# Key expansions split over three engines, and x of three batches read in one transfer

## What was changed

Of a tile's four expansions VectorE made two and GpSimd two. Now VectorE makes the first, ScalarE the second and GpSimd the other two as before. ScalarE's share is one activation (a copy scaled by the mask), placed behind the exponentials of the tile's first unit. A new semaphore `kd_act` counts it, and each place that waited for two from VectorE waits for one from each. Apart from that, x of batches 1 to 3 comes in one transfer of 1536 KB with one semaphore, where it came in three of 512 KB with a semaphore each.

```diff
-        d_x = [sem(f"d_x{i}") for i in range(B)]
+        d_x = [sem("d_x_first"), sem("d_x_rest")]
...
-            for b in range(1, B):
-                sp.dma_start(x[:, b * T:(b + 1) * T, :], xv[b]).then_inc(d_x[b], 16)
+            sp.dma_start(x[:, T:NT, :].rearrange("p (b t) d -> p b t d", t=T), xv[1:B].rearrange("b p t d -> p b t d"))\
+              .then_inc(d_x[1], 16)
...
                 if b and s == 0:
-                    act.wait_ge(kd_dve, 2 * T * b)
+                    act.wait_ge(kd_dve, T * b)
+                    act.wait_ge(kd_act, T * b)
                     act.wait_ge(kd_pool, 2 * T * b)
...
+            def expand_k(tt):
+                b, t = tt // T, tt % T
+                act.wait_ge(stack_k, b * C8 + C8)
+                if tt >= KD:
+                    act.wait_ge(st_ps, 4 * (tt - KD) + 4)
+                act.activation(kd[0:ROWS, tt % KD, :, :, 1, :],
+                               ks[0:ROWS, :, t * P:(t + 1) * P].rearrange("p c (b s) -> p c b s", b=2), ACT.Copy,
+                               scale=const(cst, "headmask")[0:ROWS, 1:2]).then_inc(kd_act, 1)
...
             act.wait_ge(c_ones, 6)
+            expand_k(0)
             for u in range(-4, UNITS):
                 tt, g = u // 4, u % 4
                 if u >= 0:
                     exp_unit(u)
+                if g == 0 and tt + 2 < NT:
+                    expand_k(tt + 2)
...
+                dve.wait_ge(d_x[n], 16)
                 for i in batches:
-                    dve.wait_ge(d_x[i], 16)
                     for t in range(i * T, (i + 1) * T):
                         dve.bn_stats(st6[:, t, :], x[:, t, :]).then_inc(c_stats, 1)
...
-                for i in (0, 1):
+                for i in (0,):
                     dve.tensor_scalar(kd[0:ROWS, tt % KD, :, :, i, :],
...
-                    pe.wait_ge(kd_dve, 2 * tt + 2)
+                    pe.wait_ge(kd_dve, tt + 1)
+                    pe.wait_ge(kd_act, tt + 1)
                     pe.wait_ge(kd_pool, 2 * tt + 2)
```

More of the change, by code:

```diff
@@ L272, in attention_a @@
             "at_s at_sub at_e at_p at_t at_pt at_o at_red").split()]
-        (kd_dve, kd_pool, s_ps, smax, nmh_ready, nm_t, nm_row, st_ps, exps, vd_ready, pv, ol_ready) = [
+        (kd_dve, kd_pool, kd_act, s_ps, smax, nmh_ready, nm_t, nm_row, st_ps, exps, vd_ready, pv, ol_ready) = [
             sem(n) for n in (
-                "kd_dve kd_pool s_ps smax nmh_ready nm_t nm_row st_ps exps vd_ready pv ol_ready").split()]
+                "kd_dve kd_pool kd_act s_ps smax nmh_ready nm_t nm_row st_ps exps vd_ready pv ol_ready").split()]
         ol_out = [sem("ol_out_even"), sem("ol_out_odd")]
@@ L355, in _ @@
                 if tt == 13:
-                    sp.wait_ge(kd_dve, 2 * NT)
+                    sp.wait_ge(kd_dve, NT)
+                    sp.wait_ge(kd_act, NT)
                     sp.wait_ge(kd_pool, 2 * NT)
```

## The program it belongs to

```python
x = x + _L0_attn_a_ref(_layernorm(x, axis=-1), ...)
...
qb = q.reshape(B, H, Nb, S, DH)      # S = 64 rows in a block, DH = 8
kb = k.reshape(B, H, Nb, S, DH)
vb = v.reshape(B, H, Nb, S, DH)
sc = jnp.einsum('bhnqd,bhnkd->bhnqk', qb, kb) * scale
causal = jnp.tril(jnp.ones((S, S), dtype=bool))
out_local = jnp.einsum('bhnqk,bhnkd->bhnqd', _masked_softmax(sc, causal), vb)
```

## Where the time went without the edit

| what | before |
| --- | --- |
| time, median of 3 runs | 1303.66 us (1301.34 to 1307.62) |
| time of the profiled execution | 1306.09 us |
| span of the profiled execution | 1304.3 us |
| mean granted TensorE clock | 0.869 of full speed |
| busy over the span | PE 1065.9, DVE 667.6, ACT 405.8, POOL 367.5 us |
| from 120 to 160 us: busy | PE 35.61, DVE 28.80, ACT 19.74, POOL 17.98 us |
| from 160 to 200 us: busy | PE 38.36, DVE 20.75, ACT 20.47, POOL 20.77 us |
| from 200 to 240 us: busy | PE 37.01, DVE 25.18, ACT 14.49, POOL 24.08 us |
| from 240 to 280 us: busy | PE 36.01, DVE 23.89, ACT 22.32, POOL 19.93 us |

### Profiler output for the unedited kernel

How to read it: one execution, slowest core, us unless ns; L and a number is a source line. 1 busy time by engine, 2 the same in 40 slices (tenths; PEclk the granted TensorE clock), 3 DMA queues, 4 the chain that set the end, 5 groups by cost and what they waited for, 6 DMA issues and landing times.

```text
span 1304.3 us, 21629 instructions
## 1 busy us (share of the span) xinstructions
PE 1065.9 (82%) x7304; PEld 679.9 (52%) x7305; DVE 667.6 (51%) x1366; ACT 405.8 (31%) x898; POOL 367.5 (28%) x368
## 2 busy tenths in 40 slices
PE   1969898988977776688679999965776999999990
PEld 0435555554734434274446666643665565666660
DVE  3345656474555455368683333327874643333334
ACT  3315444454321020122223333322331323333330
POOL 1345554655100000013651222211220271222220
PEclk9979998998876676659889999977886999999995
DMA  9900000010120000073651111112101131111116
GB/s 321 212 9 5 18 12 18 11 58 12 34 74 5 25 1 1 1 246 97 204 178 46 56 56 56 60 60 65 49 17 43 59 119 39 57 61 61 56 41 201
DMA packets 58141, 89.50 MB, mean 69 GB/s; under 512 B 6560, under 2 KB 43552, under 8 KB 57952
## 3 DMA queue, kind: packets, MB, share of 16 engines
q1 hardware_dynamic: 36000, 56.07, 14.2%
q0 software_dynamic: 6816, 18.65, 4.0%
q10 hardware_dynamic: 15264, 13.94, 3.9%
HBM read 50.04 MB, written 38.35 MB: 68 GB/s over the span
## 4 chain that ended last, share of the span: by engine, by line
PE 22%; issue 13%; DVE 8%; POOL 8%; DMA 5%; ACT 1%; SPq 1%; POOLq 0%; DVEq 0%; ACTq 0%
PE bank L2204 19%; POOL slots_x L1716 4%; POOL slots_y L1729 3%; PE bank L2300 2%; DMA stage<-in_we 1%; DMA gat<-slots_y 1%; DVE work L1604 1%; PE bank L2261 1%; DMA slots_x<-xnb,slot_i 1%; DVE wh L2017 1%; DVE x L2100 1%; DVE xnb L1939 1%; POOL place_i L1723 1%; DMA rows_s<-xnb 1%; POOL wl L1696 1%
## 5 line engine op out<-in xcount | busy, mean ns | idle before, releaser
L2046 DVE TENSOR_TENSOR work<-bank,work 128x512 f32<-128x512 f32 x110 | 75.9, 690 | 257.7 <-ACT work L1805 257.4
L2204 PE MATMUL bank<-wh,xh 128*128 (+1 forms) x440 | 170.9, 388 | 0.4 <-issue 0.4
L2204 PE MATMUL bank<-wl,xh 128*128 (+1 forms) x440 | 170.5, 388 | 0.0
L1729 POOL DMA_INDIRECT slots_y<-work,place_i x78 | 76.6, 983 | 271.7 <-ACT work L1818 267.0
L2204 PE MATMUL bank<-wh,xl 128*128 (+1 forms) x440 | 133.6, 386 | 0.0
L2204 PE MATMUL bank<-wh,hTh 128*128 (+1 forms) x440 | 121.9, 277 | 9.8 <-DVE hTl L2050 9.8
L2204 PE MATMUL bank<-wh,hTl 128*128 (+1 forms) x440 | 122.2, 278 | 0.0
L2204 PE MATMUL bank<-wl,hTh 128*128 (+1 forms) x440 | 122.1, 277 | 0.0
L428 POOL TENSOR_SCALAR kd<-ks,cst 104x1024 bf16<-104x1024 bf16 x32 | 90.8, 2849 | 65.1 <-ACT ks L540 32.6
L1818 ACT ACTIVATE work<-bank 128x256 f32<-128x256 f32 x78 | 29.9, 383 | 224.1 <-PE bank L2204 212.8
L1805 ACT ACTIVATE work<-bank 128x512 f32<-128x512 f32 x110 | 65.3, 594 | 80.2 <-PE bank L2204 70.1
(11 more groups left out here) (263 smaller groups left out, 2006.7 us busy)
## 6 DMA issues: line engine op xcount, KB each, us to landing
stage<-in_we SPq DMA_DIRECT2D x27, 512.0 KB, 4.7
slots_x<-arena SPq DMA_DIRECT2D x1, 10023.0 KB, 47.5
xs<-slots_x ACTq DMA_DIRECT2D x78, 128.5 KB, 2.1
gat<-slots_y SPq DMA_DIRECT2D x32, 256.0 KB, 3.1
rows_s<-xnb SPq DMA_DIRECT2D x32, 128.0 KB, 3.3
xs<-rows_s ACTq DMA_DIRECT2D x28, 128.0 KB, 2.4
x<-in_x SPq DMA_DIRECT2D x4, 512.0 KB, 13.6
ol_s<-ol SPq DMA_DIRECT2D x16, 128.0 KB, 1.7
```

What stands on the lines that cost most here:

```text
L1729: pool.indirect_dma_start(slots_y, bass.IndirectOffsetOnAxis(ap=place_i[:, j:j + 1], axis=0), ysb[:, j % 2, :], None).then_inc(y_out[j % 2 ...
L2046: dve.tensor_tensor(hh[:, par, :], bank[U[par]][:, :], sg[:, par, :], ALU.mult).then_inc(h_ready, 1)
L2204: return pe.matmul(out, lhs, rhs, start=start, stop=stop, skip_group_check=True)
```

## Forecast, written ahead of the run

The prediction took TensorE to bound the stage of the tiles. It summed +3.0 us for the opening, 0 for the stage and -0.5 us before the first tile to +2.5 us, or 1306.2 us, range 1298 to 1313 us.

## On the chip

Change in run time: -0.44%.

The changed kernel takes 1296.27 us (median of 12 runs, 1290.85 to 1302.48) against 1301.85 us of the kernel before (median of 12). The ratio is 0.9956, 95% interval 0.9936 to 0.9976: 5.7 us less, 3.1 to 8.3. In a second set of runs the same kernel gave 0.9959 (0.9936 to 0.9983).

The account below looks back on a forecast made before the run.

Parts of the forecast that it names:

- The opening: Before the tiles: one transfer of x moves statistics, casts, TensorE's start and all behind them 3.0 us later.
- A gain of 0.5 us ahead of the first tile: Before the first tile TensorE waits for VectorE's pair; ScalarE's piece can be done early, gaining 0.5 us once.
- ScalarE was to take 1.0 us for each expansion: In the tiles, ScalarE needs about 1.0 us per expansion, 16 us over 16 tiles, behind an exponential.
- neither on the path: Over 16 tiles VectorE sheds 7 to 17 us and ScalarE takes on 16, with TensorE not delayed by either.
- 0 for the stage of the tiles: In the stage of the tiles TensorE is the bound, so moving the expansions changes the time by 0 us.
- An expansion was costed at 0.44 us: In the tiles, one expansion costs VectorE 0.44 us, sometimes 1.1 us where two took 2.17.
- The faster side: VectorE's pair had delayed maxima and rotations TensorE waits for: up to 10 us back, 1296 us; faster by over 0.5%, chance 0.12.

## Looking back

### Why the prediction was wrong

The main cause of the measured outcome, 1296.27 us instead of 1301.85, is three waits of TensorE for the gate rows, the next batch's gates, in the stage of the 16 tiles. VectorE's expansions stand right ahead of these rows, and one expansion instead of two there cut each wait from 2.00 to 1.14 us and with it most of the clock falls that follow. With VectorE making just these three expansions twice in the changed kernel, the time rose from 0.9956 of the kernel before to 1.0026. With just these three pairs moved behind the gate rows in the kernel before, and nothing given to ScalarE, it fell to 0.9937. With the pairs of all the other tiles moved, it stayed at 0.9997. The place is shown by this; how the gain divides between waits and clock is less certain.

Step by step:

- The opening was forecast to move all by 3.0 us, since one transfer of x lets VectorE's statistics begin only behind the last byte. Right: the statistics began at 21.04 instead of 17.92 us, ran 0.4 us shorter, and TensorE started 2.74 us later. With the transfer changed alone the ratio was 1.0006 (0.9983 to 1.0029), which can hold these 2.7 us and can't show them. So the delay is shown at TensorE's start alone.
- A gain of 0.5 us ahead of the first tile was forecast: it was 0.4, the wait for the first expansions going from 3.9 to 3.5 us.
- ScalarE was to take 1.0 us for each expansion, off the path. It took 1.14, and TensorE's waits for ScalarE's copies of queries and keys stayed at 3.4 and 2.6 us. Right.
- That taking work from VectorE and giving it to ScalarE puts "neither on the path", so 0 for the stage of the tiles, is the step that failed. What lies behind the start gave back some 8 us (5.7 in all, and the 2.7 of the later start), 5.5 of them up to the twelfth tile. The 0 came from busy shares: TensorE busy 36 to 38 of 40 us and VectorE with 11 to 19 us of gaps. Both are averages. TensorE's 2 to 4 us of idle time in a stretch are few, and a wait of 2.00 us in each of three batches was a large part of them. It was released by VectorE, whose two expansions stood ahead of the releasing operation with three others between. TensorE's waits in the kernel before, between 95 and 420 us, have this row (us in total, times, longest), and what stood ahead of the releaser was not followed back:

```profile
PE bank L1138 <- DVE gate L749: 6.0, 3, 2.0
```

- An expansion was costed at 0.44 us, "sometimes 1.1". At the place that counts the pair took 1.42: additions of GpSimd ran beside it, and the second expansion took 0.94 us instead of 0.48. So taking one away there was worth 0.86 and not 0.44 us. The Trainium skill, in "SBUF — State Buffer", section "Who interferes with whom", says that VectorE's `tensor_scalar` can enter modes in which it takes a port pair shared with GpSimd and that one of the two then waits; the trace agrees for GpSimd's additions, 0.48 us where GpSimd was idle and 0.94 beside one. Beside GpSimd's own expansions it shows little of that: an expansion of VectorE that ran wholly beside one of them took 0.47 us, and GpSimd's 2.93 instead of 2.85.
- The clock was not in the sum at all. From TensorE's first projection to the twelfth tile, four kernels with gate waits of 2.0 us (the one before, that with the transfer changed alone, that with the pairs of the other tiles moved, that with three expansions made twice) took 251.8 us in the mean, and three executions with the new expansions and waits of 1.14 us took 246.3 us: 5.5 us less. The waits named above are 3 x 0.86 + 0.4 = 3.0 us shorter, but others grew (in the first profile of the changed kernel those for the pooling's copies by ScalarE from 2.1 to 2.3 us, and idle time that nothing in the profile ends from 2.2 to 2.5), and TensorE's idle time as a whole fell by 1.9 us, from 27.6 to 25.7. Its busy time fell by 3.6 us for the same matmuls, and that is what the clock gave back. The Trainium skill, in "TensorE: Matmul & The Clock Gate", Part 1, says that the throttled state is the default and that "activity releases the throttle"; the falls agree with it, ten behind twelve waits of 2.0 us and one behind twelve waits of 0.98 to 1.15.
- The faster side had been named, as a pair on VectorE that delays what TensorE waits for, worth up to 10 us and 1296 us. Faster by over 0.5% got a chance of 0.12, and the delay was placed at maxima and rotations. The kind was right and the place was not; that its 1296 us agree with the 1296.27 measured is in part luck, as the forecast started from 1303.66 us, the median of three runs, where 12 runs have 1301.85.

The sum as it came out, to the twelfth tile: +2.7 for the opening, -1.9 for idle time, -3.6 for the clock, -2.8 us. Measured were -5.7 (-8.3 to -3.1). So 3 us are not explained: -2.8 lies just outside the interval, and its clock term is itself a mean of few profiles, in which the lead at the sixteenth tile was 3.8 us and not 5.5, and at the end of the first layer 5.8. The recorded runs point to the clock for the rest, without showing it: in the four sets of runs with short waits (two of the changed kernel, one with the expansions changed alone, one with the three pairs moved) the mean granted clock was 0.878 to 0.880 over the whole execution, in all sets with waits of 2.0 us 0.875 to 0.877. The part of the program behind the first layer is no steady witness: from the last addition onto x in the first layer to the end the eight profiles took 745.4 to 753.9 us for the same instructions, and the least of them belongs to the kernel with the three expansions made twice, whose median is among the slowest.

### What to carry to other kernels

A busy share near one says that the remaining waits are few, not that they are nobody's: list the waits of the engine that bounds the stage, and for each follow the releasing engine back over its last few instructions, since every piece of work in that run of instructions is on the path, however idle the engine is on average. Where a cheap operation stands there, moving it behind the releasing one was worth as much here as giving it to another engine (0.9937 against 0.9946, intervals 0.0046 and 0.0062 wide). And a transfer that feeds a chain in pieces should not be joined into one only to save a semaphore or an issue: here TensorE started 2.7 us later by it.

### What the runs showed of the hardware

- Waits of TensorE of 2.0 us in an otherwise dense stage cost more here than their length. Stretches between the same copies of two tiles four apart took 66.4 to 66.6 us with waits of 0.98 to 1.15 us and no fall, 68.4 to 68.6 us with a wait of 2.0 and a fall of about 3 us, and 70.1 us with a wait of 2.0 and a fall of about 7 us: the last is 3.5 us for 0.86 us of waiting. A short wait is no guarantee: with 1.14 us of waiting and a fall of about 3 us such a stretch took 68.0 us, twice in one execution.
- The times of one kernel scatter with the granted clock: among the 12 runs of the changed kernel the fastest, 1290.85 us, had a mean clock of 0.883, and the slowest, 1302.48 us, had 0.873. With such a scatter a difference of 2.7 us is seen at TensorE's start in the profile, and hardly in the medians.
- ScalarE's copy of 104x1024 bf16 with a scale for each partition took 1.13 to 1.15 us in all 16 cases, with GpSimd's own expansions running beside each for most of it. VectorE's ran from 0.48 to 1.05 us in the same kernel. It went with what GpSimd was doing: VectorE was as fast wholly beside an expansion of GpSimd as beside nothing, and slower beside its additions and subtractions of two tensors (0.55 to 1.49 us in the profiles of before and after, by how much of it overlapped) and beside a memset (0.77). From the changed kernel:

```profile
102.77 2.93 POOL L429 TENSOR_SCALAR kd<-ks,cst 104x1024 bf16<-104x1024 bf16 x1
104.33 0.47 DVE L822 TENSOR_SCALAR kd<-ks,cst 104x1024 bf16<-104x1024 bf16 x1
```
